# One in five source rows looked up on TensorE in a pass of their own, and the running maximum's carry copied by ScalarE

### Which function is being tuned?

```python
w_m = (efeat @ W_msg + b_msg).reshape(E, in_f, -1)
w_a = (efeat @ W_attn + b_attn).reshape(E, in_f, -1)
h_src = feat[src][:, :, None]
e1, e2 = w_m * h_src, w_a * h_src
seg_max = jax.ops.segment_max(e2, dst, num_segments=N)
ex = jnp.exp(e2 - seg_max[dst])
attn = ex / jax.ops.segment_sum(ex, dst, num_segments=N)[dst]
ft = jax.ops.segment_sum(e1 * attn, dst, num_segments=N).sum(axis=1)
```

### What does the change do?

The last three columns of every turn's 15 are no longer gathered. Between the third layer and the maxima pass, 11 turns look up 15 such columns each: SyncE broadcasts their keys, VectorE makes the one-hots and masks, TensorE does 90 matmuls of 208 columns, and VectorE multiplies by the mask and sums straight into `rows_of`. GpSimd gathers the other four parts of each turn; ScalarE's copy of part 3 counts for two in `l3_rows`. In the maxima pass the copy of the carry leaves VectorE; ScalarE does it in `maxima`, after `SE` and before the copies from PSUM, and for this loads the step's group number into a register.

```diff
             with pool.Fori(0, TURNS) as it:
-                    for part in range(PARTS):
+                    for part in range(PARTS - 1):
...
-                copy(rows_of[:, ds(col, G), :], ring[:, c:c + G, 0:F]).then_inc(l3_rows, 1)
+                copy(rows_of[:, ds(col, G), :], ring[:, c:c + G, 0:F]).then_inc(l3_rows, 1 + (part == PARTS - 2))
...
             def maxima(s, par):
+                g = groups_of(ACTE, s, 1)[0]
...
                 A_se.on(nc.scalar.activation(SE[par], distance_a, ACT.Relu, scale=-1.0, bias=one_col[:]))
+                A_scan.wait(act, s + 1)
+                copy(carry[:, :, ds(g + 1, 1)], run_max[par][:, :, GE - 1:GE]).then_inc(ev("A_carry"), 1)
                 act.wait_ge(ev("A_trb"), s + 1)
...
-                        empty_part(it * 2 + (half + 1), part, src_i)
+                        if part < PARTS - 1:
+                            empty_part(it * 2 + (half + 1), part, src_i)
                         maxima(it * (2 * PARTS) + step, step % 2)
...
+            split(xn[:])
+            for t in m_ohs:
+                do(v.memset(t.rearrange("p m w -> p (m w)"), 0.0))
...
+            def m_find(it, par):
+                v.tensor_tensor(m_masks[par]..., iota..., shi..., ALU.is_equal).then_inc(mk, 1)
+                dve.wait_ge(mr, it * 16 + 16)
+                for m in range(HALVES):
+                    ins = v.tensor_scalar(m_ohs[par][:, m, 0:MI * P], m_row[0:P]..., lows[:, m:m + 1], None, ALU.is_equal)
+                ins.then_inc(mo, 1)
+            def m_mult(it, par, j):
...
+                v.tensor_tensor(m_picked[j], source, m_masks[par][:, G * j:G * j + G, :].unsqueeze(2).to_broadcast([P, G, F, TH]), ALU.mult).then_inc(mp, 1)
+            def m_reduce(it, j):
+                dve.wait_ge(mp, it * PARTS + (j + 1 + PARTS))
+                v.tensor_reduce(rows_of[:, ds(it * (PARTS * SLOTS) + (j * SLOTS + SLOTS - G), G), :], m_picked[j], X, ALU.add).then_inc(md, 1)
...
+            dve.wait_ge(md, TURNS + 2 * PARTS)
             do(v.memset(Macc, 0.0))
...
-            def a_carry(s, sl, g):
-                A_scan.wait(dve, s + 1)
-                v.tensor_copy(carry[:, :, ds(g + 1, 1)], run_max[sl][:, :, GE - 1:GE]).then_inc(ev("A_carry"), 1)
...
-                a_carry(s, sl, g)
...
+            def m_look_up(it, par, j):
+                if j == 0:
+                    pe.wait_ge(mo, it + 2)
+                freed = {0: 0, 4: 1}.get(j, j + 1 - PARTS)
+                pe.wait_ge(mp, it * PARTS + (freed + PARTS))
+                for c in range(G):
+                    for m in range(HALVES):
+                        for q in range(3):
+                            ins = mm(bank[:, 2 * (j % 4) + c // 2, (c % 2) * 256:(c % 2) * 256 + UW], m_ohs[par]..., parts[:, q, m, :, :]...)
+                ins.then_inc(mt, 1)
...
+            pe.wait_ge(md, TURNS + 2 * PARTS)
             A_w.give(pe)
```

More of the change, by code:

```diff
@@ L258, in build @@
         rel_oh = [cut(R, SLOTS * P + 5, dt=BF16) for _ in range(2)]
+        MI = PARTS * G
+        m_x = Carve(big)
+        m_row = m_x(128, PARTS, GE, dt=BF16)
+        m_ohs = [m_x(P, HALVES, MI * P + 5, dt=BF16) for _ in range(2)]
+        m_picked = [m_x(P, G, F, TH) for _ in range(PARTS)]
+        m_masks = [m_x(P, MI, TH) for _ in range(2)]
         cut = Carve(big)
-        cut.at = 0
         xT = cut(F, N)
@@ L351, in build @@
         u_x, u_s, u_val, u_stage, u_sum, u_acc = (sem(f"u_{x}") for x in ("x", "s", "val", "stage", "sum", "acc"))
+        mr, mo, mk, mt, mp, md = (sem(f"m_{x}") for x in ("row", "oh", "mask", "te", "pick", "red"))
         u_hi, u_r1, u_mid, u_r2, u_lo = (sem(f"u_{x}") for x in ("hi", "r1", "mid", "r2", "lo"))
@@ L551, in _ @@
             sp.dma_start(table[3].rearrange("(t p) f -> p t f", p=P), xn[:]).then_inc(ev("wrote"), 16)
+            sp.wait_ge(ev("parts_ready"), 5)
+            with sp.Fori(0, TURNS // PARTS) as it:
+                sp.wait_ge(mo, it + 1)
+                settle(sp)
+                rows_at = key_dram[:, ds(it * (PARTS * SLOTS * P), PARTS * SLOTS * P)].rearrange("u (i w) -> u i w", i=PARTS)[:, :, (SLOTS - G) * P:SLOTS * P]
+                sp.dma_start(m_row, rows_at.to_broadcast([128, PARTS, GE])).then_inc(mr, 16)
+            sp.wait_ge(md, TURNS + 2 * PARTS)
             for par in range(2):
@@ L1355, in _ @@
             layernorm(2).then_inc(ev("tab"), 1)
+            dve.wait_ge(ev("tab"), 4)
+            split(xn[:])
+            for t in m_ohs:
+                do(v.memset(t.rearrange("p m w -> p (m w)"), 0.0))
+            dve.sem_inc(mo, 1)
+            dve.sem_inc(mp, PARTS)
+            dve.sem_inc(md, 2 * PARTS)
+            v.memset(nt[2][:], 0.0).then_inc(ev("parts_ready"), 1)
+            def m_find(it, par):
+                v.tensor_tensor(m_masks[par].rearrange("p (i k) t -> p i k t", i=PARTS), iota[0:P, 0:TH].unsqueeze(1).unsqueeze(1).to_broadcast([P, PARTS, G, TH]),
+                                shi[:, ds(it * (PARTS * SLOTS), PARTS * SLOTS)].rearrange("p (i k) -> p i k", i=PARTS)[:, :, SLOTS - G:SLOTS].unsqueeze(3).to_broadcast([P, PARTS, G, TH]), ALU.is_equal).then_inc(mk, 1)
+                dve.wait_ge(mr, it * 16 + 16)
+                for m in range(HALVES):
+                    ins = v.tensor_scalar(m_ohs[par][:, m, 0:MI * P], m_row[0:P].rearrange("p i w -> p (i w)"), lows[:, m:m + 1], None, ALU.is_equal)
+                ins.then_inc(mo, 1)
@@ new lines, in m_mult @@
+            def m_mult(it, par, j):
+                dve.wait_ge(mt, it * PARTS + (j + 1))
+                dve.wait_ge(md, it * PARTS + (j + 1) + PARTS)
+                if j == 0:
+                    dve.wait_ge(mk, it + 1)
+                b = 2 * (j % 4)
+                source = bank[0:P, b:b + 2, :].rearrange("p b w -> p (b w)")[:, 0:G * 256].rearrange("p (g w) -> p g w", g=G)[:, :, 0:UW].rearrange("p g (f t) -> p g f t", f=F)
+                v.tensor_tensor(m_picked[j], source, m_masks[par][:, G * j:G * j + G, :].unsqueeze(2).to_broadcast([P, G, F, TH]), ALU.mult).then_inc(mp, 1)
@@ new lines, in m_reduce, with m_turn @@
+            def m_reduce(it, j):
+                dve.wait_ge(mp, it * PARTS + (j + 1 + PARTS))
+                v.tensor_reduce(rows_of[:, ds(it * (PARTS * SLOTS) + (j * SLOTS + SLOTS - G), G), :], m_picked[j], X, ALU.add).then_inc(md, 1)
+            def m_turn(it, par, ahead=True):
+                m_mult(it, par, 0)
+                m_mult(it, par, 1)
+                m_reduce(it, 0)
+                m_mult(it, par, 2)
+                m_reduce(it, 1)
+                if ahead:
+                    m_find(it + 1, 1 - par)
+                m_mult(it, par, 3)
+                m_reduce(it, 2)
+                m_mult(it, par, 4)
+                m_reduce(it, 3)
+                m_reduce(it, 4)
@@ L1356, in _ @@
+            n_m = TURNS // PARTS
+            m_find(0, 0)
+            m_turn(0, 0)
+            with dve.Fori(0, (n_m - 3) // 2) as it:
+                for j in range(2):
+                    m_turn(it * 2 + (j + 1), 1 - j)
+            m_turn(n_m - 2, 1)
+            m_turn(n_m - 1, 0, ahead=False)
+            dve.wait_ge(md, TURNS + 2 * PARTS)
             do(v.memset(Macc, 0.0))
@@ L1667, in _ @@
             te_pass("l2")
+            def m_look_up(it, par, j):
+                if j == 0:
+                    pe.wait_ge(mo, it + 2)
[4 more added lines that the diff above has]
+                        for q in range(3):
+                            ins = mm(bank[:, 2 * (j % 4) + c // 2, (c % 2) * 256:(c % 2) * 256 + UW], m_ohs[par][:, m, (G * j + c) * P:(G * j + c) * P + 128],
+                                     parts[:, q, m, :, :].rearrange("p f t -> p (f t)"), start=(m == 0 and q == 0), stop=(m == HALVES - 1 and q == 2))
+                ins.then_inc(mt, 1)
+            pe.wait_ge(ev("parts_ready"), 5)
+            for j in range(PARTS):
+                m_look_up(0, 0, j)
+            with pe.Fori(0, (TURNS // PARTS - 1) // 2) as it:
+                for i in range(2):
+                    for j in range(PARTS):
+                        m_look_up(it * 2 + (i + 1), 1 - i, j)
+            pe.wait_ge(md, TURNS + 2 * PARTS)
             A_w.give(pe)
```

### Where does the old version spend its time?

One profiled execution on the slowest core, in us unless ns is written; L12 is line 12 of the kernel. 1 busy time (PEld: TensorE's weight loads), 2 busy tenths in 40 slices (PEclk: granted clock), 3 DMA queues, 4 the chain that ended last, 5 costly groups with the idle time before them and its releaser, 6 DMA issues. The chain is left out here.

```text
span 5845.3 us, 123510 instructions
## 1 busy us (share of the span) xinstructions
PE 4365.7 (75%) x28821; PEld 3131.2 (54%) x28822; DVE 4299.0 (74%) x7439; ACT 2933.5 (50%) x6167; POOL 3401.5 (58%) x2627
## 2 busy tenths in 40 slices
PE   0248885777658888858884777777777899999994
PEld 0246664656545666636663655655556455555552
DVE  4756653555469999956663777777778899999998
ACT  1436653656423333326661555555556455555552
POOL 2047773666457777727773777777772344444442
PEclk9579986888769898869996999999999899999997
DMA  2423332444423333323332333333333122222221
GB/s 85 172 72 91 91 89 60 121 114 120 108 63 79 77 83 79 77 52 88 91 92 61 64 65 65 64 65 65 64 64 67 57 66 66 65 66 65 66 66 25
DMA packets 384233, 451.95 MB, mean 77 GB/s; under 512 B 154895, under 2 KB 316378, under 8 KB 384065
## 3 DMA queue, kind: packets, MB, share of 16 engines
q1 hardware_dynamic: 308710, 429.80, 26.1%
q0 software_dynamic: 73920, 21.42, 5.5%
q10 hardware_dynamic: 1560, 0.18, 0.0%
HBM read 396.47 MB, written 52.05 MB: 77 GB/s over the span
## 5 line engine op out<-in xcount | busy, mean ns | idle before, releaser
L626 POOL DMA_INDIRECT work<-table,work x990 | 1210.0, 1222 | 833.8 <-issue 516.8
L611 POOL DMA_INDIRECT ring<-table,stage x825 | 997.2, 1209 | 325.0 <-issue 324.1
L1605 PE MATMUL bank<-msplit,work 125*128 125x208 bf16 x8910 | 1050.8, 274 | 94.7 <-DVE wide L994 39.7
L1605 PEld LDWEIGHTS bank<-msplit,work 125*128 125x128 bf16 x8910 | 831.3, 106 | 154.2 <-DVE wide L994 40.7
L648 POOL DMA_INDIRECT wide<-x_table,wide x495 | 610.9, 1234 | 322.3 <-issue 136.3
L1376 DVE TENSOR_TENSOR_SCAN work<-work,carry,bank 128x375 f32<-128x375 f32 x600 | 563.5, 981 | 249.8 <-issue 240.0
L672 ACT ACTIVATE wide<-wide 125x240 f32 (+2 forms) x715 | 313.3, 447 | 826.6 <-DVE wide L1017 381.9
L668 POOL TENSOR_TENSOR work<-work 125x768 f32<-125x768 f32 x200 | 364.5, 1823 | 576.7 <-ACT work L880 576.7
L1615 PE MATMUL bank<-wide 125*128 x2700 | 399.7, 200 | 343.4 <-issue 259.7
L994 DVE TENSOR_TENSOR wide<-bank,work 125x416 f32<-125x416 f32 (+1 forms) x825 | 444.8, 544 | 286.5 <-PE bank L1605 279.9
L1615 PEld LDWEIGHTS bank<-wide 125*128 125x128 bf16 x2700 | 261.2, 100 | 571.6 <-issue 507.1
(11 more groups left out here) (251 smaller groups left out, 8208.7 us busy)
## 6 DMA issues: line engine op xcount, KB each, us to landing
wide<-S_dram SPq DMA_DIRECT2D x240, 480.0 KB, 3.4
work<-pen_dram SPq DMA_DIRECT2D x300, 187.5 KB, 3.3
work<-key_dram SPq DMA_DIRECT2D x165, 281.2 KB, 3.9
work<-in_dst_flat SPq DMA_DIRECT2D x200, 183.1 KB
work<-ef_parts SPq DMA_DIRECT2D x500, 72.5 KB
S_dram<-work SPq DMA_DIRECT2D x60, 480.0 KB, 2.5
wide<-rel_dram SPq DMA_DIRECT2D x55, 468.8 KB, 4.7
ef_parts<-wide SPq DMA_DIRECT2D x330, 58.6 KB
```

The costliest lines, as they stand in the source:

```text
L611: pool.indirect_dma_start(out=ring[:, k, 0:width], out_offset=None, in_=source, in_offset=bass.IndirectOffsetOnAxis(ap=stage[:, k:k + 1].b ...
L626: pool.indirect_dma_start(out=tring[par][:, NT + k, :], out_offset=None, in_=source, in_offset=bass.IndirectOffsetOnAxis(ap=tstage[par][:, ...
L1605: ins = mm(bank[:, j % 4, c * 256:c * 256 + UW], oh[par][:, m, (2 * j + c) * P:(2 * j + c) * P + 128], parts[:, q, m, :, :].rearrange("p f ...
```

### What were the times without the change?

| | us |
|---|---|
| time before, median of 3 runs (5843.58 to 5854.13) | 5851.93 |
| the profiled execution's own time | 5847.16 |
| its span | 5845.3 |
| first gather of the maxima pass starts at | 3179.9 |
| last gather of the maxima pass starts at | 4427.2 |
| first matmul of the pass for the sums starts at | 4572.1 |
| gathers of the maxima pass, 825, busy | 997.2 |
| the pass's scans on VectorE, 600, busy | 563.5 |

### What happened to the run time?

The edit saved 1.7% of the run time.

The changed kernel takes 5751.11 us (median of 4 runs, 5744.79 to 5755.49) against 5853.03 us for the kernel before (4 runs): a ratio of 0.9829 (95% interval 0.9817 to 0.9841), about 100 us gained where 44 us were forecast. The two profiled spans, 5845.3 and 5753.1 us, differ by 92.2 us; the layers ahead of the change happened to end 6.3 us later in the trace of after.

The account below looks back on a forecast made before the run. The prediction took GpSimd's gathers, 4.53 us a step, to bound the maxima pass. Saving 178 us there less a net 134 us for the new pass gave 44 us gained: 5808 us, range 5765 to 5870 us.

Parts of the forecast that it names:

- What bounds the kernel where the change acts: Maxima pass: GpSimd's gathers set the pace, three a step at 1.51 us each, 4.53 us a step.
- That the gain comes from the fewer gathers: Maxima pass: twelve gathers for five steps let GpSimd go at 3.62 us a step; 178 us saved over 270 steps.
- The step once the gathers are out of the way: Maxima pass: VectorE needs 3.88 us a step behind the last gather, 3.87 us after the change, 0.66 us saved a step.
- VectorE as the limit: Maxima pass: with gathers at 3.62 us a step, VectorE becomes the limit at 3.87 us.
- the carry's worth: Maxima pass: VectorE loses a 0.2 us copy, worth less than 0.1 us a step; ScalarE's load adds a little.
- The cost of the new pass: Ahead of the maxima pass: 12 us a turn, 132 us for eleven turns; about 134 us net with the other terms.
- The three other terms: Around the new pass: 16 us for splitting, clearing and first keys; refilling like the gathers' earlier start; 14 us off for gathers ahead.
- The gathers that run ahead: Beside the new pass: the first two turns' gathers run early, taking some 14 us off the cost.
- The rival: Maxima pass: ScalarE's register load and carry delay scans to 4.1 us a step, taking 69 us away, near 5877 us; slower 0.20.

### Why was the prediction wrong, point by point?

**What bounds the kernel where the change acts: right.** The prediction said that GpSimd's gathers, three per step at 1.51 us, set the maxima pass at 4.53 us a step. With only the copy of the carry moved to ScalarE and all gathers kept, the step stayed 4.53 us and the time 1.0003 of before.

**That the gain comes from the fewer gathers: right, and it is the main cause.** The kernel is 1.7% faster because GpSimd's gathers no longer hold each step of the maxima pass at 4.53 us. With a fifth of the gathers replaced by lookups and the carry left on VectorE, the kernel took 5753.95 us, 0.9838 of before; with both parts it took 0.9829. From the first scan to the last, 1346.8 us became 1118.7, a saving of 228 us, for 127.8 us paid ahead of the first scan.

**The step once the gathers are out of the way: the step of the prediction that failed, a term that was mis-sized.** The prediction took VectorE's pace behind the last gather as 3.88 us a step, from one pair of steps of 7.75 us, and with the carry's move ended at 3.87. The pairs alternate: that one, with a gap of 1.46 us at the loop's top, was the longer kind; the next had a gap of 0.84 us and took 7.13. Four steps were 14.89 us, 3.72 a step, in that same trace. The changed kernel runs at 3.74. Over the 270 steps that the prediction counted, 0.79 us a step is saved and not 0.66, which is 213 us and not 178: 35 of the 56 us by which the forecast fell short.

**VectorE as the limit, and the carry's worth: the mechanism was not quite the one named.** The prediction took VectorE's pace as the next limit, took a little off it for the carry that VectorE loses and added a little for ScalarE's. Both are nothing in the time; that the two nearly cancelled in its sum, 3.88 to 3.87, is luck. The step is set by a circle of waits: the first scan of a loop's two steps, then TensorE's two transposes, weights and sums (3.3 us from the scan's end to the sum's), then the add that waits for that sum, and only behind this add in VectorE's instruction order the register loads of the next turn of the loop. A shorter busy time on VectorE lengthens the gap by as much (1.19 us with the carry on VectorE, 1.33 without). Two edits that act on this circle alone, and leave VectorE's work and the gathers as they are, brought the step to the gathers' 3.63 us. With the registers loaded once in four steps the kernel took 5705.68 us, and first to last scan 1084.7 us against the changed kernel's 1118.7. With the add one step later, so that the loads need not wait for the sum, it took 5689.07 us, and first to last scan 1069.2.

The Trainium skill, page "DMA: Bandwidth & Descriptors", section "Latency and other measured facts", puts a register load's floor at about 600 ns and says that the compiler unrolls four times to spread it. Here that floor does not hold: in the changed kernel VectorE's two loads at one of its loop tops took 968 and 537 ns, and ScalarE's load of one register took 273 ns at the least. The unrolling does what the page says: with VectorE's loop four steps long, the gaps at the loop's top in four steps went from 1.60 and 0.98 us to one of 1.78, with 0.16 us left where the other top had been.

**The cost of the new pass: the second mis-sized term, 17 us too high.** The prediction reckoned 12 us a turn and a net cost of 134 us. The turn took 10.5 us, 115 us for the eleven and not 132. Five products and five sums took 8.0 us, as reckoned (the 416-column rows, scaled in proportion, would give 8.7). The one-hots and the mask together took 1.8 us (two of 0.74 us and one of 0.35) against an estimate of 2 to 4, and matmuls and products overlap nearly in full. The three other terms nearly cancelled. From the end of layer three's normalised x to the first product of the pass, which holds the splitting, the clearing and the first keys, the trace has 21.4 us where 16 were estimated. From the end of the pass to the first scan it has 12.7 us, less than the 21.4 us from x to the first scan in the kernel before, to which the prediction set it equal. The gathers that run ahead, taken at some 14 us, were worth about 11. In the kernel before, the fourth scan came 24.7 us after the first, some 11 us more than three steps of 4.53, because ScalarE first emptied a whole turn of the ring:

```profile
3191.57 1.87 DVE L1376 TENSOR_TENSOR_SCAN work<-work,carry,bank 128x375 f32<-128x375 f32 x2
...
3216.29 1.88 DVE L1376 TENSOR_TENSOR_SCAN work<-work,carry,bank 128x375 f32<-128x375 f32 x2
```

The changed kernel starts with two turns gathered and has no such hole. From x to the first scan it takes 127.8 us longer than the kernel before; with the hole counted, the net cost was 127.8 - 11 = 117 us.

**The rival, that ScalarE's register load and carry bring the step to 4.1 us: did not happen.** In 950 us of the changed kernel's maxima pass ScalarE idles 216 us ahead of its copy from PSUM, waiting for TensorE, and its register load (median 0.28 us) fits beside its copies. The price that the prediction set on this rival, 69 us, counts 300 steps; over the 270 of its own sum, 0.23 us more a step is 62 us.

The sum: 178 - 134 = 44 us were forecast. Measured between layer three's x and the last scan are 100 us: 213 for the steps, less 117, and some 4 us that these terms do not account for. The direction and the cause held, the size did not, as both mis-sized terms erred to the same side, and the time fell below the stated range.

### What carries over to other kernels?

When one engine's pace is to be replaced by the next limit, read that next limit over a whole period of what repeats (here two turns of the loop, four steps), from a stretch of the same trace in which the first engine is already out of the way; one interval out of an alternating series is a coin's toss. Idle time called "issue" at a loop's top is a cost like any other: look at which wait stands last in front of the register loads, and move that wait or load less often, before work is moved off the engine. An instruction taken off an engine whose loop runs through another engine's wait can buy nothing, as here the copy of the carry.

### What did the runs show of the hardware that was not expected?

Register loads of VectorE's sequencer alternate in length from one turn of the loop to the next. In the changed kernel's trace behind the last gather, the load of four registers took 968 ns at one loop top and 357 at the next, and the load of two that follows it 537 and 526. That is the difference between the gaps there, 1.60 and 0.98 us. With the loop four steps long nothing alternates: from 3400 to 4200 us the load of six registers took about 1.42 us in every turn and the load of four behind it 0.34. Why a load of four registers takes 0.34 us in one place and 0.97 in another is not known. VectorE's comparison with bf16 on both sides ran 1875 columns in 0.74 us, while its products of 624 columns in 32 bit, read from PSUM, took 0.81 us.
